# Taking 54 products of constants out of TensorE's list in a four-stage transformer kernel

### Which function is being tuned?

```
# x: (32, 256, 128) float32
x = layernorm(x + attention_0(x))      # 16 heads of 8, rotary q and k, softmax over 256 keys
x = layernorm(x + ffn_0(x))            # silu gate 128->512, gelu 512->512 twice, 512->128
x = layernorm(x + attention_1(x))      # 16 heads of 8, biases, head mask
x = layernorm(x + local(x))            # two layers of:
#   h = shift_token(x); q, k, v = h @ wqkv (8 heads of 64); l2norm, rotary with decay
#   windows of 64 tokens that see the window before; x += o @ wo
#   h = layernorm(shift_token(x)); x += (a * gelu(g)) @ w2 + b2, with a, g = h @ w1 + b1
```

### What does the change do?

`busy1` and `busy2` and their 54 products go; `busy0` stays, under the name `busy`. With `busy1` its semaphore goes, on which the first product of the local layers waited together with another. Apart from the removed entries all lists are the same.

```diff
-BUSY_TIMES = (16, 30, 24)
+BUSY_TIMES = 16
...
                     pe.wait_ge(*self.region_free)
                     if layer == 0:
-                        for wait in self.banks_handed:
-                            pe.wait_ge(*wait)
+                        pe.wait_ge(*self.bank_handed)
...
-        "1, project1 2, prob1 1, rank1 1, tail 1, prob1 1, rank1 1, project1 1, busy1 1, prob1 1, rank1 1, values1 1, "
-        "peaks1 1, prob1 1, rank1 1, prob1 1, rank1 1, busy1 2, project1 1, busy1 3, prob1 1, rank1 1, project1 1, "
-        "busy1 2, project1 1, prob1 1, rank1 1, prob1 1, rank1 1, values1 1, prob1 1, rank1 1, prob1 1, rank1 1, "
-        "busy1 3, prob1 1, rank1 2, prob1 1, values1 1, busy1 1, prob1 1, rank1 1, prob1 1, rank1 1, busy1 1, peaks1 "
-        "1, busy1 2, close1 1, prob1 1, rank1 1, prob1 1, rank1 1, values1 1, rank1 1, prob1 1, values1 1, prob1 1, "
-        "rank1 1, prob1 1, rank1 1, busy1 1, close1 1, busy1 1, prob1 1, rank1 2, busy1 4, peaks1 1, prob1 1, rank1 "
-        "2, values1 1, prob1 1, rank1 2, prob1 2, rank1 1, busy1 3, prob1 1, rank1 2, prob1 1, values1 1, busy1 6, "
+        "1, project1 2, prob1 1, rank1 1, tail 1, prob1 1, rank1 1, project1 1, prob1 1, rank1 1, values1 1, peaks1 "
+        "1, prob1 1, rank1 1, prob1 1, rank1 1, project1 1, prob1 1, rank1 1, project1 2, prob1 1, rank1 1, prob1 1, "
...
-        "1, weigh1 4, gated6 1, weigh1 1, busy2 4, weigh1 1, busy2 3, gated7 1, gated6 1, busy2 1, gated6 1, gated7 "
-        "1, busy2 4, gated6 1, gated7 1, gated6 1, gated7 1, busy2 1, gated7 1, busy2 2, gated7 1, busy2 1, gated7 1, "
-        "busy2 8"),
+        "4, gated6 1, weigh1 2, gated7 1, gated6 2, gated7 1, gated6 1, gated7 1, gated6 1, gated7 4"),
...
-    busy_sems, ident = Semaphores(nc, "busy"), consts["ident"][:, :]
-    busy = [KeepBusy(busy_sems, "start", consts["ones"][:, :], of_bank(7), BUSY_TIMES[0], [(ones_made, 1)]),
-            KeepBusy(busy_sems, "middle", ident, of_bank(7), BUSY_TIMES[1], [(ident_in, 16), network_end]),
-            KeepBusy(busy_sems, "end", ident, of_bank(3), BUSY_TIMES[2], [(ident_in, 16), (local.exp_done, PAIRS * 2 * BATCH)])]
-    network.banks_handed, local.banks_handed = busy[0].end, [busy[1].end, (attention.qk_taken, 4 * BATCH)]
+    busy_sems = Semaphores(nc, "busy")
+    busy = KeepBusy(busy_sems, "start", consts["ones"][:, :], of_bank(7), BUSY_TIMES, [(ones_made, 1)])
+    network.banks_handed, local.bank_handed = busy.end, (attention.qk_taken, 4 * BATCH)
```

More of the change, by code:

```diff
@@ L1028, in __init__ @@
         self.turn_free, self.score_free, self.prob_free = turn_free, score_free, prob_free
-        self.banks_handed = None
+        self.bank_handed = None
         self.w_qkv_parts = sb("w_qkv_parts", [P, 2, 3, INNER], F32R)
@@ L2031, in _ @@
                 "network": network.tensor(pe), "tail": network.tail_tensor(pe),
-                **{f"busy{i}": program.tensor(nc, pe) for i, program in enumerate(busy)},
+                "busy": busy.tensor(nc, pe),
                 "prep0": local.prep_tensor(pe, 0), "turns0": local.turns_tensor(pe, 0), "score0": local.score_tensor(pe, 0), "weigh0": local.tensor(pe, 0),
```

### Where does the old version spend its time?

One profiled execution on the slowest core, in us unless ns is written; L12 is line 12 of the kernel. 1 busy time (PEld: TensorE's weight loads), 2 busy tenths in 40 slices (PEclk: granted clock), 3 DMA queues, 4 the chain that ended last, 5 costly groups with the idle time before them and its releaser, 6 DMA issues. The chain is left out here.

```text
span 432.8 us, 10450 instructions; the slowest of 8 cores (429.9 to 433.0 us)
## 1 busy us (share of the span) xinstructions
PE 387.5 (90%) x3772; PEld 273.9 (63%) x3772; DVE 334.5 (77%) x759; ACT 298.0 (69%) x605; POOL 187.9 (43%) x288
## 2 busy tenths in 40 slices
PE   6479788999997999999999889998989899999885
PEld 5334343457885677565645667776878687777685
DVE  7388689885237585989998978999999899976745
ACT  1326476785325456776678679899999899969542
POOL 6497431201001031222376959573849482830202
PEclk9688999999999999999999999999999999999999
DMA  7451211023000212151001060101010101001000
GB/s 195 138 159 46 78 52 27 3 53 129 1 0 16 61 26 54 30 138 43 3 3 28 2 204 10 37 2 39 14 27 2 39 2 39 2 14 39 3 12 24
DMA packets 26529, 19.42 MB, mean 45 GB/s; under 512 B 4176, under 2 KB 23120, under 8 KB 26480
## 3 DMA queue, kind: packets, MB, share of 16 engines
q1 hardware_dynamic: 23888, 17.59, 15.3%
q10 hardware_dynamic: 2592, 1.18, 1.1%
HBM read 8.60 MB, written 0.52 MB: 21 GB/s over the span
## 5 line engine op out<-in xcount | busy, mean ns | idle before, releaser
L598 DVE TENSOR_REDUCE attention_row_max<-psum 128x2 f32<-128x512 f32 x128 | 81.6, 683 | 19.7 <-PE psum L513 19.0
L642 ACT ACTIVATE attention_prob<-psum 128x512 f32<-128x512 f32 x128 | 71.9, 598 | 32.1 <-PE psum L543 26.9
L1495 POOL TENSOR_TENSOR local_qk<-local_terms 128x256 f32<-128x256 f32 x64 | 46.9, 755 | 24.9 <-DVE local_terms L1320 24.8
L1507 POOL TENSOR_TENSOR local_rlength<-local_length_held,base_minus_half 128x8 f32<-128x8 f32 x32 | 53.8, 1680 | 2.7
L1447 ACT ACTIVATE local_prob_q<-psum,local_bias,local_rlength 128x128 f32<-128x128 f32 x128 | 48.2, 462 | 3.9 <-DVE local_bias L1355 3.5
L85 PE MATMUL psum<-network_hid,network_h_parts 128*128 128x512 f32 x192 | 47.1, 398 | 1.2 <-DVE network_whole L943 1.2
L543 PE MATMUL psum<-attention_q_stack,attention_k_stack 64*128 64x256 bf16 x256 | 41.8, 278 | 6.5 <-DMA attention_q_stack<-attention_max_rows 3.4
L85 PE MATMUL psum<-local_w_qkv_parts,local_shifted_parts 128*128 128x512 f32 x144 | 45.1, 425 | 2.7 <-DVE local_shifted_parts L90 1.2
L513 PE MATMUL psum<-attention_k_stack,attention_q_stack 64*128 64x256 bf16 x256 | 42.9, 284 | 4.1 <-DVE attention_row_max L598 4.0
L1320 DVE TENSOR_TENSOR local_terms<-psum,local_rotary 128x512 f32<-128x512 f32 x64 | 40.9, 680 | 1.5 <-ACT local_squares L1406 1.5
L85 PEld LDWEIGHTS psum<-network_hid,network_h_parts 128*128 128x128 f32 x192 | 35.1, 188 | 10.7 <-issue 1.7
(11 more groups left out here) (203 smaller groups left out, 969.4 us busy)
## 6 DMA issues: line engine op xcount, KB each, us to landing
attention_q_stack<-attention_qk_part SPq DMA_DIRECT2D x48, 64.0 KB, 2.0
attention_k_stack<-attention_qk_part SPq DMA_DIRECT2D x30, 64.0 KB, 2.0
local_v_middle<-local_v SPq DMA_DIRECT2D x12, 132.0 KB, 2.3
local_w_qkv<-in_local_w_qkv SPq DMA_DIRECT2D x2, 768.0 KB, 7.8
attention_k_stack<-attention_qk_part ACTq DMA_DIRECT2D x18, 64.0 KB, 2.4
network_whole<-in_ffn_h SPq DMA_DIRECT2D x1, 1024.0 KB, 9.7
network_hid<-in_ffn_h SPq DMA_DIRECT2D x1, 1024.0 KB, 7.5
gated_w<-in_gated_w SPq DMA_DIRECT2D x2, 384.0 KB, 3.6
```

Source lines behind the costliest of these rows:

```text
L598: self.nc.vector.tensor_reduce(self.row_max[m % 2][:, :, 2 * u + e], self.scores_q[e], AX.X, ALU.max).then_inc(self.max_found, 1)
L642: self.nc.scalar.activation(self.prob[u % 4][:, e, :, :], self.scores_k[e], ACT.Exp, scale=float(HD) ** -0.5).then_inc(self.exp_done, 1)
L1495: nc.gpsimd.tensor_tensor(to[:, :, e, :], own[:, :, e, :], other[:, :, 1 - e, :], ALU.add).then_inc(self.added, 1)
L1507: nc.gpsimd.tensor_tensor(self.rlength[m % T_RING][:, use, :], self.length2_held[:, use, :], self.consts["minus_half"][:, 0:LHEADS], ALU.p ...
```

### What were the times without the change?

| | before |
|---|---|
| time, median of 3 | 437.18 us (436.37 to 437.28) |
| profiled execution | 435.0 us; spans of the cores 429.9 to 433.0 us |
| TensorE matmul busy (page of the slowest core, span 432.8 us) | 387.5 us (90%) |
| VectorE busy | 334.5 us (77%) |
| ScalarE busy | 298.0 us (69%) |
| GpSimd busy | 187.9 us (43%) |
| granted clock of TensorE, mean of a core | 0.972 to 0.988 |
| products of the identity, L1799 | 108 records, 16.4 us |

### What did the forecast say?

No engine alone was taken to bound the middle, and waits between engines the end. Savings of 1.0 us in the middle and 0.4 us at the end gave 437.2 - 1.4 = 435.8 us, range 433.9 to 437.7.

### Faster or slower?

The kernel now needs 1.1% more time.

| | before | after |
|---|---|---|
| time, median | 436.77 us (4 runs, 436.14 to 437.28) | 443.02 us (4 runs, 440.30 to 444.67) |
| ratio, 95% interval | | 1.0106 (1.0062 to 1.015) |
| profiled execution | 435.0 us | 442.17 us |
| spans of the cores | 429.9 to 433.0 us | 431.4 to 440.0 us |
| granted clock, mean of a core | 0.972 to 0.988 | 0.945 to 0.969 |

A forecast was written before the change was run, and what follows sets the result against it.

The forecast's parts named there:

- The middle keeps its clock: Where the first 30 products stand, 179 to 209 us: granted clock should stay as before, judged from 1.00 at 245 to 255 us.
- 1.0 us of the middle's 6.7 us of products reach the end: Between 179 and 209 us: 30 products of 0.22 us, mostly where TensorE would wait anyway; 1.0 us put on the path.
- 0.4 us at the end: Last 24 products: 0.1 us for four at 412.04 us, 0.1 for the next three, 0.22 at 423.14 us.
- the one product in front of a gate: At 423.14 us, among the last 24: said to delay a gate's products by 0.22 us.
- The strongest other way: Last 15 us: clock falls to 1.2 GHz, some products take twice as long, 439.5 us; all slower outcomes 0.16.
- TensorE has real work in most of it: In the tail: the reason given for holding a clock fall there possible, though unlikely.

### Why was the prediction wrong?

It said 435.8 us, 1.4 us faster, in a range of 433.9 to 437.7; the kernel took 443.02 us against 436.77 (ratio 1.0106, 1.0062 to 1.015), and in a second set 440.73 against 438.84 (1.0039, 1.0012 to 1.0066).

**The main cause.** The 54 products kept TensorE at 2.4 GHz while it waited for other engines. 30 of them stood in what is called the middle here, from the last copy of the network's output to the last row maximum of the second attention (44.4 us on the slowest core before); 24 stood in the tail, from the last residual sum to the end (18.2 us). For each group there are three profiled executions with it and three without it, 24 cores each. Without the 30, the granted clock falls to 1.2 GHz in the middle on 15 cores of 24, and one such fall of 3.4 us costs about 1.4 us; without the 24, it falls in the tail ahead of TensorE's last real product on 19 of 24, which costs 0.6 to 1.1 us. With them it falls in these places on none, and taking out one group brings falls in its own place alone. With all 54 products kept in their places but 16 columns wide instead of 128 the clock fell on four cores of eight, so the place in the order alone does not hold it; what in a product's work does was not isolated. On cores that kept the clock the middle took 43.0 to 43.2 us in seven cases of nine (44.0 and 44.1 in the others), against 43.8 to 44.6 with the products; with one fall it took 44.3 to 44.7, with two 45.4 and 45.6, with three, one of them twice as long, 48.6. During a fall a score product took 418 ns instead of 269. Each core has its own number of falls and the slowest of eight counts: in the first profile it was the one with three.

With the falls counted in, the middle of the average core in these profiles gave back all it had saved (44.3 us against 44.2), and the tail lost 0.7 us (18.9 against 18.2). Over all timed executions the average core became 0.6 us longer with the 24 alone taken out and 0.6 with the 30 alone. In the second set with both out the average core became 1.7 us longer (432.76 to 434.44) and the slowest 1.9 (436.5 to 438.4).

**"The middle keeps its clock" failed, and with it the sum.** This was read off one stretch, at 245 to 255 us, where TensorE was busy 7.85 us of 10 at clock 1.00 without any constant product. One such row shows that this stretch held its clock, not that another of a like share will: in the changed kernel the clock fell behind stretches with 4.28 us busy of 6.20 (69%) and 5.66 of 6.80 (83%) on core 4, while core 7 of the same execution kept it through 7.33 us busy of 10. The products stood where the real work leaves gaps (with the 30 taken out alone, TensorE's weight loads on one core waited 6.9 us for exponentials and 4.0 us for row maxima in these 44 us), and an average over 10 us with the products in it hides those gaps. The Trainium skill says ("TensorE: Matmul & The Clock Gate", "What's actually happening") that the slow clock is the default and that activity releases it. The runs fit that: taking TensorE work out brought the slow clock. The Trainium skill says in the same section that the watch over this activity runs freely and is not reset when a kernel starts. It would fit this that eight cores with one program fell at different places, or not at all; no run isolates it.

**"1.0 us of the middle's 6.7 us of products reach the end" had the right size where the clock holds.** The middle shrank by 1.2 us (44.2 to 43.0) on most cores without a fall. The falls gave it back. A further 0.3 us was given back between the first and last residual sums, at full clock for all that the records show (the mean of eight cores was 145.2 to 145.3 us in the three traces with the middle products, 145.6 in the three without; single cores lie at 144.7 to 146.0); why was not isolated.

**"0.4 us at the end" was too much.** Where the clock held until the last real products, the tail took 18.2 us with the products and 18.2 without. So they stood in waits; also the one product in front of a gate, counted in full at 0.22 us because the chain of waits listed it, was not worth its time. A step that the chain names last was not the only one that could have been last.

**The strongest other way was named, with too small a chance and in one place only.** The prediction held a fall of the clock in the last 15 us possible, at 439.5 us, and gave all slower outcomes 0.16. It happened on 19 cores of 24, so "TensorE has real work in most of it" did not hold the clock. Its price was 0.6 to 1.1 us and not the 3.7 us between 435.8 and 439.5, since the fall comes late and ends again, or lasts into the final normalisation that TensorE has no part in. With only the end products out the kernel took 436.98 us, ratio 0.9996 (0.9971 to 1.0022); with only the middle ones out 437.95 us, 1.0025 (0.9997 to 1.0052).

**What is not the change.** In the first pair of profiles 2.2 of the 7.0 us between the slowest cores lie ahead of the first removed product. The unchanged kernel, profiled again, also had a core that reached that point at 180.2 us, as late as the changed kernel's slowest (180.3). How late a core comes there goes with its clock at the start: in that trace the core that came at 180.2 us had a mean granted clock of 0.83 in its first 90 us, the one that came at 174.9 had 0.92. The first four timed runs of the change probably drew long first stretches; that its second set gave 0.39% and not 1.06% fits this but does not prove it, and no run isolated it. An influence of one half of the change on the other is not excluded either, but the average core shows none beyond the noise: 0.6 us for each half alone, 1.7 for both, with a standard error of 0.4.

### What carries over to other kernels?

Work that computes nothing may be what keeps TensorE's clock; before taking it out, look at what TensorE would wait for in its place, and give a fall of the clock a chance and a price from rows, in every place that loses such work. Where eight cores run one program, compare pieces of all eight between fixed instructions: the two causes of opposite sign here (1.2 us saved, about 1.4 us lost for each fall) separate within one trace, though the kernel's time shows almost nothing. When the metric is the slowest core, read the mean of all cores as well: it is less noisy, and it showed 0.6 us for each half where the times showed nothing clear. A cost that strikes cores at random can count for more than its mean, but here it hardly did (1.9 us on the slowest core, 1.7 on the average one).

### What did the runs show of the hardware that was not expected?

- With the constant products out, one and the same program on eight cores of one execution had no, one, two or three stretches at 1.2 GHz in the same piece of work. The kernel before, with them, shows 1.2 GHz in several stretches of its first 75 us, and the point at 175 us moves by 5.3 us between cores (174.9 to 180.2).
- A float32 product with 128 columns of weights took 0.25 us with 16 moving columns and 0.27 with 128 (1.51 and 1.61 us for six). The Trainium skill ("TensorE: Matmul & The Clock Gate", "LDWEIGHTS (loading the stationary operand)") says that a load takes the number of weight columns divided by 1.2 GHz, whatever the rows; by it an estimate is 107 ns a load, and 213 for the two records of a product. The trace has 252 ns a product back to back, and each load record itself lasts 192 ns in the median, so the measurements decide. The columns that move hardly count: 16 instead of 128 saved 6% of the time.
